# A fused attention and expert layer: three elementwise pieces move from VectorE to GpSimd

### What is the reference?

```python
xn = layernorm(x)
h = rmsnorm(xn) * attn_norm_w
q, k, v = h @ w_q, h @ w_k, h @ w_v            # 16 heads of 16, 4 kv heads
q, k = rope(q), rope(k)
ao = softmax(causal(q @ k.T / 4)) @ v
x1 = xn + ao @ w_o                             # the residual sum: normed input + projection
hm = rmsnorm(x1) * moe_norm_w
top-2 of 8 experts by softmax(hm @ gate_w), weights normalised
s = x1 + sum_e weight_e * ((silu(hm @ w1_e) * (hm @ w3_e)) @ w2_e)
g = silu(ffn(xn))                              # gated FFN, inner size 704, scaled weights
out = x + s * g                                # the last addition: the input
```

### Which lines change?

The second remainder (`part_low`), the normed input of the residual sum (`residual_x`) and the addition of the input at the end (the last lines of `finish`) are issued by GpSimd instead of VectorE, with the same shapes. The count `x_used` is split in two, because two engines now use the loaded rows: `x_left` counts the rows read by GpSimd, `x_used` those that VectorE normalises for the next batch. In GpSimd's order a second remainder stands before and one behind the two rope products of a round; the additions of the second chunk stand at the end of a batch.

```diff
@@ -326,7 +326,8 @@
         pchain0 = sem("pchain0")

         x_in = [count(f"x_in{i}", 16 * 3 * TILES // 4, 16) for i in range(4)]
-        x_used = count("x_used", 2 * TILES, TILES)
+        x_left = count("x_left", TILES)
+        x_used = count("x_used", TILES, TILES)
         st_done = count("st_done", CHUNKS, CHUNKS)
         rstd_done = count("rstd_done", CHUNKS, CHUNKS)
         ratt_done = count("ratt_done", CHUNKS, CHUNKS)
@@ -556,8 +557,10 @@

                     wait_apart(sp, fin_done.sem, fin_done.at(b, 0))
                     wait_apart(sp, x_used.sem, x_used.at(b, 0))
+                elif n < TILES + 4:
+                    wait_apart(sp, x_left.sem, x_left.at(b, n - 3))
                 elif n < 2 * TILES + 4:
-                    wait_apart(sp, x_used.sem, x_used.at(b, n - 3))
+                    wait_apart(sp, x_used.sem, x_used.at(b, n - 3 - TILES))
                 else:
                     wait_apart(sp, fin_done.sem, fin_done.at(b, (n - 2 * TILES - 4) // 2 + 1))

@@ -684,6 +687,31 @@
                         last = nc.gpsimd.tensor_tensor(o, s, cos.to_broadcast(list(o.shape)), ALU.mult)
                     last.then_inc(ra_done.sem, 1)

+                def part_low(i):
+                    pool.wait_ge(pmid_done.sem, pmid_done.at(b, i + 1))
+                    t = slice(i * P, (i + 1) * P)
+                    nc.gpsimd.tensor_tensor(qkT[:, 6:9, t], rr[:, i % 2, :, :], qkT[:, 3:6, t], ALU.subtract)\
+                        .then_inc(parts_out.sem, 1)
+
+                def residual_x(c, u):
+
+                    i = c * CT + 2 * u
+                    for n in (i, i + 1):
+                        wait_apart(pool, x_in[n % 4].sem, x_in[n % 4].at(b, 16 * (n // 4 + 1)))
+                        nc.gpsimd.tensor_scalar(x1[:, n, :], xr[:, n % 4, :], rstd[:, n:n + 1], nmr[:, n:n + 1],
+                                                ALU.mult, ALU.add).then_inc(x_left.sem, 1)
+
+                def finish(c, u):
+
+                    i = c * CT + 2 * u
+                    v = x1[:, i:i + 2, :].rearrange("p t d -> p (t d)")
+                    wait_apart(pool, gmul_done.sem, gmul_done.at(b, 2 * c + u + 1))
+                    for n in (2 * TILES + i, 2 * TILES + i + 1):
+                        wait_apart(pool, x_in[n % 4].sem, x_in[n % 4].at(b, 16 * (n // 4 + 1)))
+                    n = 2 * TILES + i
+                    nc.gpsimd.tensor_tensor(v, v, xr[:, n % 4:n % 4 + 2, :].rearrange("p t d -> p (t d)"), ALU.add)\
+                        .then_inc(fin_done.sem, 1)
+
                 def pool_side(steps):
                     for kind, *at in steps:
                         if kind == "r2":
@@ -695,6 +723,10 @@
                             link(nc.gpsimd.tensor_scalar(ptmp2[:, c, :], ptmp2[:, c, :], EPS, None, ALU.add))
                             nc.gpsimd.tensor_tensor(r2[:, c, :], ptmp2[:, c, :], half_neg[:, 0:CT], ALU.pow)\
                                 .then_inc(r2_done.sem, 1)
+                        elif kind == "resx":
+                            residual_x(*at)
+                        elif kind == "finish":
+                            finish(*at)
                         elif kind == "stats":
                             factors(b, at[0], link)

@@ -726,15 +758,20 @@
                     if ready:
                         pool.wait_ge(mpart_done.sem, mpart_done.at(b, ready))
                     pool.wait_ge(ra_done.sem, ra_done.at(b, TILES))
+                    pool.wait_ge(parts_out.sem, parts_out.at(b, TILES))
                     nc.gpsimd.memset(ks[SROWS:SROWS + MROWS, :, :], -1.0).then_inc(ones_done, 1)
                     pool.wait_ge(ones_done, 1)

                 rope(0)
                 rope(1)
                 for j in range(CHUNKS * FM):
+                    if 2 <= j <= TILES // 2 + 1:
+                        part_low(2 * j - 3)
                     for i in (2 * j + 2, 2 * j + 3):
                         if i < TILES:
                             rope(i)
+                    if 1 <= j <= TILES // 2:
+                        part_low(2 * j - 2)
                     if b == 0 and j == TILES:
                         ones_below_k()
                     pool.wait_ge(fhi_done.sem, fhi_done.at(b, j + 1))
@@ -764,6 +801,8 @@
                     nc.gpsimd.tensor_tensor(gu_lo[:, n % 3, :], sgm[:, n % 2, :], gu_hi[:, n % 3, :].bitcast(F32),
                                             ALU.subtract).then_inc(mlo_done.sem, 1)
                     pool_side(BESIDE_EXPERTS.get((n, "b"), []))
+                for u in range(2):
+                    finish(CHUNKS - 1, u)
                 assert k[0] == PCHAIN, k[0]

             for b in range(B):
@@ -1058,12 +1097,6 @@
                     nc.vector.tensor_tensor(rr[:, i % 2, :, :], ps_spare[:, 1, 0:3 * P].rearrange("p (a t) -> p a t", a=3),
                                             qkT[:, 0:3, i * P:(i + 1) * P], ALU.subtract).then_inc(pr_done.sem, 1)

-                def part_low(i):
-                    dve.wait_ge(pmid_done.sem, pmid_done.at(b, i + 1))
-                    t = slice(i * P, (i + 1) * P)
-                    nc.vector.tensor_tensor(qkT[:, 6:9, t], rr[:, i % 2, :, :], qkT[:, 3:6, t], ALU.subtract)\
-                        .then_inc(parts_out.sem, 1)
-
                 def spare_step(s):
                     if s[0] == "max":
                         _, g, c, u = s
@@ -1112,8 +1145,6 @@
                 for j in range(CHUNKS * FM):
                     if 1 <= j <= TILES // 2:
                         part_rest(2 * j - 2)
-                    if 2 <= j <= TILES // 2 + 1:
-                        part_low(2 * j - 3)
                     if 2 * j < TILES:
                         rope(2 * j)
                     for s in early[j][0]:
@@ -1125,7 +1156,6 @@
                                                    scalar=scale_u[:, m:m + 1], in1=sgf[:, j % 2, :],
                                                    op0=ALU.mult, op1=ALU.mult).then_inc(fh_done.sem, 1)
                     if 1 <= j <= TILES // 2:
-                        part_low(2 * j - 2)
                         part_rest(2 * j - 1)
                     for s in early[j][1]:
                         spare_step(s)
@@ -1188,12 +1218,6 @@
                     dve.wait_ge(moe_added.sem, moe_added.at(b, c + 1))
                     dve.wait_ge(gt_ps.sem, gt_ps.at(b, 2 * c + u + 1))
                     nc.vector.tensor_tensor(v, v, gate_bank(c, u), ALU.mult).then_inc(gmul_done.sem, 1)
-                    dve.wait_ge(gmul_done.sem, gmul_done.at(b, 2 * c + u + 1))
-                    n = 2 * TILES + i
-                    got_x(n)
-                    got_x(n + 1)
-                    nc.vector.tensor_tensor(v, v, xr[:, n % 4:n % 4 + 2, :].rearrange("p t d -> p (t d)"), ALU.add)\
-                        .then_inc(fin_done.sem, 1)

                 def dve_side(steps):
                     for kind, *at in steps:
@@ -1203,8 +1227,6 @@
                             nc.vector.tensor_tensor(aoT[1][:, k, :], side("ao", c, k),
                                                     aoT[0][:, k, :].bitcast(F32), ALU.subtract)\
                                 .then_inc(aolo_done.sem, 1)
-                        elif kind == "resx":
-                            residual_x(*at)
                         elif kind == "res":
                             residual(*at)
                         elif kind == "stt":
@@ -1242,18 +1264,10 @@
                         elif kind == "finish":
                             finish(*at)

-                def residual_x(c, u):
+                def residual(c, u):

                     i = c * CT + 2 * u
-                    for n in (i, i + 1):
-                        got_x(n)
-                        nc.vector.tensor_scalar(x1[:, n, :], xr[:, n % 4, :], rstd[:, n:n + 1], nmr[:, n:n + 1],
-                                                ALU.mult, ALU.add).then_inc(x_used.sem, 1)
-
-                def residual(c, u):
-
-                    i = c * CT + 2 * u
-                    dve.wait_ge(x_used.sem, x_used.at(b, i + 2))
+                    dve.wait_ge(x_left.sem, x_left.at(b, i + 2))
                     dve.wait_ge(wo_ps.sem, wo_ps.at(b, 2 * c + u + 1))
                     v = x1[:, i:i + 2, :].rearrange("p t d -> p (t d)")
                     nc.vector.tensor_tensor(v, v, side("wo", c, u), ALU.add).then_inc(x1_done.sem, 1)
@@ -1308,7 +1322,7 @@
             def turn_norm(b, q, bank):

                 c, k = divmod(q, KD)
-                pe.wait_ge(x_used.sem, x_used.at(b, TILES + (c + 1) * CT))
+                pe.wait_ge(x_used.sem, x_used.at(b, (c + 1) * CT))
                 for t in range(CT):
                     last = nc.tensor.transpose(ps_spare[:, bank, t * P:(t + 1) * P], xn[:, t, k * P:(k + 1) * P],
                                                ident[:, :])
```

### What did one profiled run look like?

The page is one execution under the profiler, slowest core; times in us unless marked ns, Lnnn a source line. Parts: engine busy times, 40 slices in busy tenths (PEclk is TensorE's granted clock), DMA queues, the critical chain, the costliest instruction groups (busy, mean ns, idle before and its releaser), DMA issues.

```text
span 1174.2 us, 18673 instructions
## 1 busy us (share of the span) xinstructions
PE 1051.0 (90%) x6624; PEld 631.6 (54%) x6624; DVE 824.9 (70%) x2036; ACT 582.7 (50%) x905; POOL 373.5 (32%) x696
## 2 busy tenths in 40 slices
PE   1588999999998999899998999999999889999997
PEld 1465343368875434337886533335888543333786
DVE  6668888455676888835767788855577688883565
ACT  4453665644353465572335266564335346657242
POOL 6234422132443331223434332212254233112342
PEclk9999999999999999999999999999999999999999
DMA  7275000000119000000025600000011910000002
GB/s 197 67 81 56 2 3 1 20 19 1 57 62 120 9 2 2 1 20 18 18 90 67 70 2 2 2 19 19 1 54 54 116 22 2 2 1 20 19 19 72
DMA packets 49920, 41.30 MB, mean 35 GB/s; under 512 B 9825, under 2 KB 49313, under 8 KB 49825
## 3 DMA queue, kind: packets, MB, share of 16 engines
q1 hardware_dynamic: 49824, 40.08, 19.1%
HBM read 19.74 MB, written 4.19 MB: 20 GB/s over the span
## 4 chain that ended last, share of the span: by engine, by line
PE 60%; DVE 22%; issue 5%; ACT 5%; DMA 3%; SPq 3%; POOL 2%; DVEq 0%; ACTq 0%
PE ps_main L1304 18%; PE ps_acc L1304 10%; PE ps_acc L1564 8%; PE ps_spare L1366 8%; PE ps_main L1538 6%; DVE ps_spare L1078 5%; DVE mxa L1081 5%; PE ps_spare L1304 3%; ACT pexp L910 3%; DMA qs<-qkT 2%; DVE sgf L1124 2%; PE ps_spare L1388 1%; SPq L584 1%; PE ps_spare L1598 1%; SPq L586 1%
## 5 line engine op out<-in xcount | busy, mean ns | idle before, releaser
L910 ACT ACTIVATE pexp<-ps_main 128x1024 f32<-128x1024 f32 (+3 forms) x384 | 293.3, 809 | 172.9 <-PE ps_main L1538 170.6
L1366 PE MATMUL ps_spare<-ks,qs 96*128 96x512 bf16 (+3 forms) x768 | 223.9, 331 | 41.1 <-DVE mxa L1081 12.0
L1081 DVE TENSOR_REDUCE mxa<-ps_spare 128x1 f32<-128x512 f32 (+2 forms) x304 | 198.6, 686 | 56.1 <-PE ps_spare L1370 27.2
L756 POOL TENSOR_SCALAR_AFFINE_SELECT pexp<-pexp 128x256 f32<-128x256 f32 x256 | 103.0, 410 | 355.9 <-ACT pexp L910 353.9
L1366 PEld LDWEIGHTS ps_spare<-ks,qs 96*128 96x128 bf16 x768 | 70.8, 97 | 221.1 <-DVE mxa L1081 77.0
L1538 PE MATMUL ps_main<-qs,ks 99*128 99x512 bf16 (+3 forms) x768 | 175.4, 327 | 5.0 <-ACT pexp L910 4.6
L1078 DVE CUSTOM_DVE_ANT_0 ps_spare<-ps_spare,causal 128x384 f32<-128x384 f32 (+1 forms) x256 | 156.3, 641 | 22.0 <-PE ps_spare L1366 20.5
L1564 PE MATMUL ps_acc<-pexp,vt 128*32 128x512 f32 (+3 forms) x1536 | 163.3, 498 | 1.0 <-POOL pexp L756 0.8
L764 POOL TENSOR_TENSOR gu_lo<-sgm,gu_hi 128x512 fp32r<-128x512 f32 x64 | 83.0, 1297 | 202.2 <-ACT gu_hi L929 202.2
L929 ACT ACTIVATE gu_hi<-sgm 128x512 fp32r<-128x512 f32 x64 | 40.5, 632 | 167.2 <-DVE sgm L1285 167.2
L1538 PEld LDWEIGHTS ps_main<-qs,ks 99*128 99x128 bf16 x768 | 65.6, 98 | 69.9 <-ACT pexp L910 33.7
(11 more groups left out here) (220 smaller groups left out, 2126.4 us busy)
## 6 DMA issues: line engine op xcount, KB each, us to landing
xr<-in_L_attn_x_dram SPq DMA_DIRECT2D x100, 128.0 KB, 2.2
qs<-qkT SPq DMA_DIRECT2D x96, 128.0 KB, 7.9
out_dram<-x SPq DMA_DIRECT2D x16, 256.0 KB, 2.3
ks<-qkT SPq DMA_DIRECT2D x48, 64.0 KB, 6.5
stage_w<-in_L_attn_w_dram SPq DMA_DIRECT2D x4, 512.0 KB, 4.9
stage_w<-in_L_attn_w_dram SPq DMA_DIRECT2D x1, 1024.0 KB, 5.8
stage_w<-in_L_ffn_gate_w_dram SPq DMA_DIRECT2D x1, 704.0 KB, 6.0
stage_w<-in_L_ffn_up_w_dram SPq DMA_DIRECT2D x1, 704.0 KB, 7.4
```

What stands on the lines that cost most here:

```text
L756: nc.gpsimd.affine_select(out=v, in_=v, compare_op=ALU.is_ge, fill=0.0, base=0, pattern=[[0, 2], [1, P]], channel_multiplier=-1)\
L910: nc.scalar.activation(pexp[:, n % 4, :, 0:w], ps_main[:, 2 * pr:2 * pr + 2, 0:w], ACT.Exp, scale=SCALE).then_inc(exp_done.sem, 1)
L1081: last = nc.vector.reduce_max(dst, ps_spare[:, bank_of(s), 0:nj * kn].rearrange("p (j n) -> p j n", j=nj), AX_X)
L1366: ins = nc.tensor.matmul(o, qs[0:SROWS, c, g * GH + j, (qt - c * CT) * P:(qt - c * CT + 1) * P], ks[0:SROWS, g, k0:k0 + kn], start=True, s ...
```

### How fast was the old version?

| what | value |
|---|---|
| median of 3 runs | 1174.63 us (1173.91 to 1176.61) |
| profiled execution | 1175.91 us, span 1174.2 us |
| TensorE busy | 1051.0 us (90%) |
| VectorE busy | 824.9 us (70%) |
| ScalarE busy | 582.7 us (50%) |
| GpSimd busy | 373.5 us (32%) |
| granted TensorE clock | 0.998 |
| chain that ended last | PE 60%, DVE 22%, issue 5%, ACT 5%, DMA 3%, SPq 3%, POOL 2% |

### What did the forecast say?

TensorE is 90% busy, but the change was taken to act where the engines take turns: split +5.6, attention -6.4, experts +5.2, edges and end +1.9 sum to +6.3 us, so 1181 us, range 1173 to 1188.

### Did it help?

New time over old: 1.0092, so slower.

The changed kernel took 1185.88 us (median, 1185.22 to 1187.7) against 1175.62 us for the kernel before on the same chip: 10.3 us more, a ratio of 1.0092 with an interval of 1.0080 to 1.0104. The profiled execution took 1185.37 us, with a span of 1183.6 us against 1174.2.

What follows compares the result with a forecast made beforehand.

Steps and rivals of the forecast that it cites:

- the gain beside the attention: Beside the attention, moving the normed input was clean work taken from a busy VectorE: 1.6 us a batch, -6.4 us.
- Beside the experts: Second normed pair, behind GpSimd's subtraction, ends near 541.0 instead of before 539.25, delaying TensorE's transposes: +1.3 a batch, +5.2 us.
- In the split: Split of q and k: fourth remainder, later in GpSimd's queue, releases the first chunk's copies later: +1.4 a batch, +5.6 us.
- Edges and end: GpSimd's two additions delay the next batch's rope products, +0.4 us three times, and add 0.7 at the end: +1.9 us.

### Why the prediction had the side right and the size too small

The forecast was slower by 6.3 us, to 1181 us; it came to 10.3 us more (1185.88 against 1175.62 us). The side was right. The step that failed is the gain beside the attention.

**The main cause of the outcome.** The time was lost in two places where GpSimd, which is busy only 37% of the span, hands its result late to a chain that TensorE waits on, and nothing was gained elsewhere to pay for it. Beside the experts the normed input of the second chunk's second pair stood behind GpSimd's low half of an expert, and TensorE lost 1.12 us in each batch at the transposes of the rows made from it and 0.27 to 0.30 us in the last three batches at their second group, 5.2 us in all. With that input moved ahead of the low half, still on GpSimd, the four losses of 1.12 us became 0.00 us, those behind them at most 0.02 us, and the kernel took 1182.15 us. In the split of q and k the first scores came 3.9 us later in all, mostly because VectorE's sine products of rope stood still while GpSimd's subtractions read SBUF, which held up the rope products of both engines and the remainders behind them; with the second remainder alone back on VectorE the kernel took 1181.66 us, and the loss to the first scores went to 0.4 us. The additions at the end cost 0.5 us.

**Beside the attention: 6.4 us of gain forecast, none measured.** This is the step that failed: the normed input, 1.6 us a batch, was taken for clean work lifted from a busy VectorE. The trace of before already spoke against it: right behind the first such pair VectorE waited 1.15 us for TensorE, and after the change it waits 1.87 us there; behind the second pair it waited 0.91 us before. With only the first chunk's normed input on GpSimd the kernel took 1175.56 us against 1176.69, a ratio of 0.9997 with an interval of 0.9987 to 1.0007. VectorE's 70% was an average; at these places it had spare time.

**In the split: 5.6 us of loss forecast, 3.9 measured, on the forecast path but mostly for another reason.** The step was that VectorE saves 1 us a round, while the fourth remainder, behind 2.17 us of rope products and the FFN's low half in GpSimd's queue, releases the first chunk's copies 1.4 us later. The release did come 1.3 us later (23.7 us behind the batch's first matmul, against 22.4 before), and the first scores of the second batch followed 13.0 us behind it in both kernels. But the place in the queue was worth only 0.2 to 0.4 us a batch: with both remainders ahead of the low half the release came as early as before, TensorE then waited 1.19 us for the low half, and the kernel took 1185.58 us. What I had not priced is that VectorE stands still in an operation with two inputs in SBUF while GpSimd reads SBUF. The round, from one group of eight sine products to the next, did not keep its length but grew from 5.9 to 6.4 us. The sine products of rope, two inputs in SBUF each, grew from 29.6 to 49.4 us; with the second remainder back on VectorE they took 36.5 us, so the remainders on GpSimd lengthened them by 12.9 us, most of the 19.3 us that they had cost VectorE. When memsets, without a read in SBUF, stood in GpSimd's queue instead (0.82 us from the first start to the last end, where a remainder took 0.91), eight of these products took 1.82 us instead of 3.26, the release came 22.5 us behind the batch's first matmul, and the last three batches lost 0.05, 0.18 and 0.01 us to the first scores instead of 1.35, 1.30 and 1.13; the shorter filling can account for 0.3 us of that. The time of that run, 1186.64 us, does not show it, since in its profiled execution TensorE's granted clock fell at the first scores (0.68 on the mean of those 5 us in the second batch). In the first batch the release came 1.25 us later too, but the last copy before the first scores took 5.55 us instead of 6.62, so that only 0.2 us were lost there. As far as the traces show that is luck of these two executions; with copies of equal length the split would have lost about 5 us.

The Trainium skill states the rule behind these waits in "SBUF — State Buffer", section "Who interferes with whom": a VectorE instruction with two SBUF inputs contends with a GpSimd instruction that reads SBUF, and not with one that only writes it. The trace agrees on both halves: the products wait beside GpSimd's subtractions (3.26 us for eight), and beside memsets alone a product of 128x128 took 0.28 us, as long as beside an idle GpSimd. In "Perfetto Trace Analysis", section "Optimizing Scalar/DVE Operations", it says of the port that the two engines share that "offloading operations between those two might not help"; here 43.2 us of work moved off VectorE freed 18.7 us.

**Beside the experts: 5.2 us of loss forecast, 5.2 measured.** This step held, mechanism and size: in the second batch the pair of normed inputs ended at 542.83 us and VectorE's sum started at 542.86, having waited 3.16 us for it; TensorE waited 0.96 us for the normed rows, where it had not waited before. It lost 1.12 us a batch there (4.5 us), and 0.76 us in all at the second group of these transposes.

**Edges and end: 1.9 us forecast, 0.5 measured.** At the edges the step was that GpSimd's additions hold up the next batch by 0.4 us three times. They did push GpSimd's rope products back, and the eight sine products beside them took 4.20 instead of 1.84 us; but the first remainder behind them, which waits for ScalarE, ended 10.02 us behind the second batch's first matmul in both kernels, so nothing was lost. At the end the last addition ended 4.9 us behind the start of the last matmul, against 4.4 before, where 0.7 us were forecast.

Without the attention's 6.4 us the forecast's own sum was +12.7 us. Its losses in the split and at the edges were too large, and the three together about 3 us over the measured 9.7. So half of the missing gain was hidden by errors of the other sign, and the total came nearer than its terms deserved.

### What carries over to other kernels?

Before work is taken from an engine, read what that engine waits for just behind it: if it waits for another engine, the gain is nothing, whatever its busy share. Between VectorE and GpSimd a move is no relief where VectorE's neighbouring operations have two inputs in SBUF, because they stand still while GpSimd reads. And an operation that goes to an in-order queue takes the place it is given there: ask what stands ahead of it, as one line moved forward took away the whole loss beside the experts.

### What did the runs show of the hardware that was not expected?

VectorE's eight sine products of a round took 1.30 us with GpSimd idle, 2.56 and 3.26 us beside GpSimd's two-input subtractions, and 1.82 us where memsets of 0.42 us replaced the remainders; one of 128x128 took 0.28 us beside memsets alone. VectorE's first remainders, with one input in PSUM and one in SBUF, stayed at 0.54 to 0.56 us beside the same GpSimd work.

TensorE's granted clock fell from 2.4 to 1.2 GHz for a part of the split of the second batch in the kernel after (0.83 on the mean of 10 us), shortly after TensorE had waited 2.51 us for a first remainder. The stretch from 350 to 360 us of the kernel after:

```profile
350.00:360.00 10.00, 7.49 (x29) 5.39 (x28) 6.34 (x15) 5.06 (x11) 5.86 (x7) 0.83 0.72 99
```

In the kernel before that stretch has a clock of 1.00, and so has the run with the other order in the queue, which took just as long (1185.58 us). So where the lower clock ended ahead of the wait for the copies it cost nothing that can be seen, as TensorE still waited 1.15 us for them; where it fell at the first scores, with memsets in the queue, 1.4 to 1.9 us a batch were lost behind them.
